# First attention of a four-layer model: keys-by-queries scores for the exponential, values stationary, sums on GpSimd

## What was changed

The unit of work becomes a pair of heads in one sequence (a job), in two halves of 384 and 362 queries, and in each half one step for each of the 6 tiles of keys: 192 steps in all, in one pipeline over all sequences. Nine steps ahead, the scores of 128 queries by 373 keys are made for both heads and reduced to a maximum. In its step they are made again with keys on partitions and queries along the row; a product of 0/1 columns with three bf16 parts of the negated maximum is added in PSUM, and ScalarE takes the exponential, which needs no turn. Three steps later the values (stationary, 64 columns for each head) are multiplied with the probabilities in float32, the two heads in the two halves of one PSUM bank. GpSimd adds the probabilities of the 6 tiles of keys; one product with ones then sums over partitions and spreads the sums, and VectorE takes the reciprocal and scales the outputs, which stand ready for the projection. Projections, maxima, sums, norms, logits and output projections all go through one PSUM bank. The outputs and the accumulators lie where `sh1`, `wvT2` and `wo2` are, so these three weights (4.4 MB) are loaded after the first mixture's results are written. All eight experts of the first mixture are loaded at the start; before, four of them waited for the attention's end (`late`).

```diff
-V0_PARTS = [(0, 0), (0, 1), (1, 0), (0, 2), (1, 1), (2, 0), (1, 2), (2, 1), (2, 2)]
...
+PAIRS = H0 // 2
+JOBS = B * PAIRS
+LEAD, LAG = 9, 3
+STEPS0 = 2 * NT * JOBS
+FIRST0, LAST0 = -15, STEPS0 + 7
+
+def a0_bank(tau):
+    early, late = [], []
+    for i in range(JOBS):
+        at = tau - 2 * NT * i
+        late += [(what, i, half) for what, half, when in
+                 (("k", 0, -15), ("k", 1, -14), ("q", 0, -12), ("q", 1, -11), ("v", 0, -9), ("v", 1, -8)) if at == when]
+    for j in range(2 * JOBS):
+        at = tau - NT * j
+        late += [(what, j, 0) for what, when in (("max", -1), ("sum", 8)) if at == when]
+    for b in range(B):
+        at = tau - 2 * NT * PAIRS * (b + 1)
+        early += [("Y0", b, t) for t, when in enumerate((-2, -1, 0, 4, 5, 6)) if at == when]
...
+def a0_chunk(j):
+    return (j % 2) * HALF, HALF if j % 2 == 0 else T - HALF
+
+def a0_keys(kt):
+    return LAST if kt == NT - 1 else P
...
+        duo = psum("duo", 2, 512)
+        turn = [Ring(nc, ctx, f"turn{i}", duo[:, i, :]) for i in range(2)]
+        accs = [Ring(nc, ctx, f"accs{i}", psum(f"accs{i}", 512)) for i in range(2)]
+        pair_s = Ring(nc, ctx, "pair_s", duo)
...
@@ TensorE
-                def scores(u):
-                    t, hd = divmod(u, H0)
-                    ring, r0 = wide[u % 2], DH0 * (hd % 2)
-                    opened(ring)
-                    for half in range(2):
-                        ins = mm(ring.t[:, half, 0:SC], qT[r0:r0 + DH0, hd // 2, t * P:(t + 1) * P],
-                                 kT[r0:r0 + DH0, hd // 2, half * SC:(half + 1) * SC])
-                    filled(ring, ins, ("S0", b, u))
...
-                    for k in range(NT):
-                        for x, i in ((pT0, 0), (pT0, 1), (pT0, 2), (pT0r, 0), (pT0r, 1)):
-                            ins = mm(accs[t % 2].t[:, hd * DH0:(hd + 1) * DH0], x[:, u % 3, k, :],
-                                     v0[:, k, i, hd * DH0:(hd + 1) * DH0], k == 0 and x is pT0 and i == 0,
-                                     k == NT - 1 and x is pT0r and i == 1)
...
+            def scores0(p):
+                i, u = divmod(p, 2 * NT)
+                t, half = divmod(u, 2)
...
+                opened(pair_s)
+                for hd in range(2):
+                    rows64 = slice(DH0 * hd, DH0 * hd + DH0)
+                    ins = mm(duo[:, hd, 0:SC], qT0[rows64, i % 3, t * P:(t + 1) * P],
+                             kT0[rows64, i % 3, half * SC:(half + 1) * SC])
+                filled(pair_s, ins, ("S0", p))
+
+            def scores_turned0(s):
+                j, kt = divmod(s, NT)
+                i, (q0, n), m = j // 2, a0_chunk(j), a0_keys(kt)
+                if kt == 0:
+                    moved("max", j, 0)
+                ring = wide[s % 2]
+                opened(ring)
+                for hd in range(2):
+                    rows64 = slice(DH0 * hd, DH0 * hd + DH0)
+                    mm(ring.t[0:m, hd, 0:n], kT0[rows64, i % 3, kt * P:kt * P + m], qT0[rows64, i % 3, q0:q0 + n], True, False)
+                for hd in range(2):
+                    rows64 = slice(DH0 * hd, DH0 * hd + DH0)
+                    ins = mm(ring.t[0:m, hd, 0:n], sel0[rows64, 0:m], mT0[rows64, j % 2, 0:n], False, True)
+                filled(ring, ins, ("ST0", s))
+
+            def values0(s):
...
+                for hd in range(2):
+                    ins = mm(accs[0].t[DH0 * hd:DH0 * hd + DH0, 0:n], v0[0:m, i % 3, kt, DH0 * hd:DH0 * hd + DH0],
+                             pT0[0:m, s % 6, hd, 0:n], kt == 0, kt == NT - 1)
...
+            def sums0(j):
...
+                opened(bank)
+                for hd in range(2):
+                    ins = mm(bank.t[DH0 * hd:DH0 * hd + DH0, 0:n], onesq[:, 0:DH0], acc0[:, j % 2, hd, 0:n])
+                filled(bank, ins, ("sum", j, 0))
...
+            for tau in range(FIRST0, LAST0):
+                early, late = a0_bank(tau)
+                if 0 <= tau < STEPS0:
+                    scores_turned0(tau)
+                if 0 <= tau + LEAD < STEPS0:
+                    scores0(tau + LEAD)
+                through_bank(early)
+                if 0 <= tau - LAG < STEPS0:
+                    values0(tau - LAG)
+                through_bank(late)
...
@@ SyncE
-            late = {"L0": 4, "L1": 5, "L2": 3, "L3": 0}
+            late = {"L0": 0, "L1": 5, "L2": 3, "L3": 0}
...
+                if i == 0:
+                    for g, dst, src in late_list:
+                        sp.dma_start(dst, src).then_inc(loaded[g], 16)
...
@@ GpSimd
+            def sums0(s):
...
+                    ins = pl.tensor_tensor(acc, pT0[0:m, (s - 1) % 6, :, 0:n], pT0[0:m, s % 6, :, 0:n], ALU.add)
+                else:
+                    pl.wait_ge(sums_step, (NT - 1) * j + kt - 1)
+                    ins = pl.tensor_tensor(acc, acc, pT0[0:m, s % 6, :, 0:n], ALU.add)
+                ins.then_inc(sums_step, 1)
...
@@ ScalarE
+                evac(wide[s % 2], ("ST0", s), pT0[0:m, s % 6, :, 0:n], wide[s % 2].t[0:m, :, 0:n], ACT.Exp)
...
@@ VectorE
+                dve.tensor_reduce(pm0[:, j % 2, t, half, :], duo[:, :, 0:SC], AX.X, ALU.max, negate=True)\
+                   .then_inc(pair_s.free, 1)
...
+            def out0(j):
+                (b, c), (q0, n) = divmod(j // 2, PAIRS), a0_chunk(j)
+                see("sum", j, 0)
+                dve.reciprocal(rcp0[:, 0:n], bank.t[:, 0:n]).then_inc(bank.free, 1)
+                moved("sum", j, 0)
+                see("O0", j)
+                dve.tensor_tensor(oT0[b % 2][c][:, q0:q0 + n], accs[0].t[:, 0:n], rcp0[:, 0:n], ALU.mult)\
+                   .then_inc(accs[0].free, 1)
```

More of the change, by code:

```diff
@@ L78, in side_jobs @@
     jobs = []
[L79 to L84, removed]
+    steps_f, steps_a = STREAM[stage]
+    todo = [(steps_a, stage, q, s - (q - 1) * NT) for q in range(1, B)]
+    todo += [(steps_f, "F" + stage[1], q, s - (q + 1) * NT) for q in range(B - 1)]
     for steps, what, q, at in todo:
@@ L110, with __init__ @@
 class Ring:
[L114 to L115 removed]
+    def __init__(self, nc, ctx, name, t):
+        self.t = t
         self.full = ctx.enter_context(nc.semaphore(name + "_full"))
@@ L128, in sem, with psum @@
             return ctx.enter_context(nc.semaphore(name))
-        wide = [Ring(nc, ctx, f"wide{i}", [P, 2, 512]) for i in range(2)]
-        turn = [Ring(nc, ctx, f"turn{i}", [P, 512]) for i in range(2)]
-        accs = [Ring(nc, ctx, f"accs{i}", [P, 512]) for i in range(2)]
+        def psum(name, *shape):
+            return ctx.enter_context(nc.psum_tensor(name, [P, *shape], F32))
+        wide = [Ring(nc, ctx, f"wide{i}", psum(f"wide{i}", 2, 512)) for i in range(2)]
+        duo = psum("duo", 2, 512)
+        turn = [Ring(nc, ctx, f"turn{i}", duo[:, i, :]) for i in range(2)]
+        accs = [Ring(nc, ctx, f"accs{i}", psum(f"accs{i}", 512)) for i in range(2)]
+        pair_s = Ring(nc, ctx, "pair_s", duo)
         h = sb("h", [P, NTT, P])
@@ L224, in build @@
         assert masks_end <= MIXES[0].base
-        o0, oT0 = part(512), part(512, NF, P)
-        v0r = part(NT * 512, 3, 2, 512)
+        sh1_flat = W["sh1"][:, :, :].rearrange("p a b -> p (a b)")
+        acc0 = sh1_flat[:, 4 * TP:4 * TP + 4 * HALF].rearrange("p (r a c) -> p r a c", r=2, a=2)
+        oT0 = [[sh1_flat[:, c * TP:(c + 1) * TP] for c in range(PAIRS)],
+               [W[w][:, :, :].rearrange("p a b -> p (a b)")[:, c * TP:(c + 1) * TP]
+                for w in ("wvT2", "wo2") for c in range(2)]]
         used[0] = 2 * 4096
@@ L416, in mm, with norm_half @@
                 return pe.matmul(o, l, r, start=start, stop=stop)
+            def norm_half(stage, b, half, ring):
+                pe.wait_ge(xn_ready, 2 * norm_count(stage, b) - 1 + half)
+                opened(ring)
+                for j in range(3):
+                    ins = pe.transpose(ring.t[:, j * P:(j + 1) * P], xn[:, b * NT + 3 * half + j, :], ident[:, :])
+                filled(ring, ins, (stage, "norm", b, half))
             def norm_turn(stage, b):
                 for half in range(2):
[L421 to L426, removed]
+                    norm_half(stage, b, half, turn[half])
             def turned(stage, b):
@@ L494, in _, with project0 @@
             pe.wait_ge(loaded["mix0"], n_loads["mix0"])
-            for b in range(B):
-                if b == 0:
-                    norm_turn("A0", 0)
+            bank = accs[1]
+            def project0(what, i, half):
+                b, c = divmod(i, PAIRS)
                 turned("A0", b)
-                n = 0
-                for c in range(3):
-                    ring = wide[n % 2]
-                    opened(ring)
-                    for half in range(2):
[L504 to L517, removed]
-                def scores(u):
-                    t, hd = divmod(u, H0)
-                    ring, r0 = wide[u % 2], DH0 * (hd % 2)
-                    opened(ring)
-                    for half in range(2):
```

(153 more changed lines are left out.)

209 lines of the change are left out of this document (94 added, 115 removed).

## What the kernel has to compute

```python
h = h + _L0_attn_ref(_layernorm(h, axis=-1), L0_attn_w_q, L0_attn_w_k, L0_attn_w_v, L0_attn_w_out, L0_attn_b_out)
...
        HEADS = 8
        DIM_HEAD = 64
...
        q = hidden_states @ w_q
        k = hidden_states @ w_k
        v = hidden_states @ w_v
...
            q = q / jnp.sqrt(jnp.asarray(D, q.dtype))
...
                    s = jnp.einsum('qhd,khd->qhk', qch, kch, precision=HIGHEST)
                    m = jax.lax.stop_gradient(jnp.max(s, axis=-1, keepdims=True))
                    e = jnp.exp(s - m)
                    ev = jnp.einsum('khf,qhk->qhf', vch, e, precision=HIGHEST)
                    return (ev, e.sum(axis=-1), m[..., 0])
...
            return attn @ w_out + b_out
```

## Where the time went without the edit

| | before |
|---|---|
| time, median of 3 runs | 2355.57 us |
| lowest and highest run | 2353.69 and 2355.79 us |
| span of the profiled execution | 2350.5 us |
| mean granted TensorE clock | 0.895 |
| TensorE matmul busy | 1977.5 us (84%) |
| VectorE busy | 1273.2 us (54%) |
| ScalarE busy | 976.4 us (42%) |
| GpSimd busy | 426.0 us (18%) |

### One profiled run, no edit

One profiled execution on the slowest core, in us unless ns is written; L12 is line 12 of the kernel. 1 busy time (PEld: TensorE's weight loads), 2 busy tenths in 40 slices (PEclk: granted clock), 3 DMA queues, 4 the chain that ended last, 5 costly groups with the idle time before them and its releaser, 6 DMA issues. The chain is left out here.

```text
span 2350.5 us, 43245 instructions
## 1 busy us (share of the span) xinstructions
PE 1977.5 (84%) x16022; PEld 1486.0 (63%) x16022; DVE 1273.2 (54%) x3314; ACT 976.4 (42%) x2563; POOL 426.0 (18%) x423
## 2 busy tenths in 40 slices
PE   0699999989989986789995879947957678999997
PEld 0377657757756765767784756636955444569864
DVE  0456556646556655367776357865435433228733
ACT  0355455545545542456663223413632221038700
POOL 2000000000000002432111510003645100014352
PEclk9899989989998997989897969968977789999998
DMA  1300000000000001200101240011221300002211
GB/s 45 130 2 2 1 8 2 2 1 9 2 1 8 2 29 40 54 14 8 35 8 53 57 124 8 8 41 37 71 49 32 112 14 1 5 15 59 57 48 27
DMA packets 83831, 71.68 MB, mean 30 GB/s; under 512 B 13339, under 2 KB 71774, under 8 KB 83244
## 3 DMA queue, kind: packets, MB, share of 16 engines
q1 hardware_dynamic: 73707, 48.58, 6.9%
q0 software_dynamic: 9920, 20.34, 3.8%
HBM read 50.57 MB, written 18.31 MB: 29 GB/s over the span
## 5 line engine op out<-in xcount | busy, mean ns | idle before, releaser
L416 PE MATMUL wide<-shared 128*128 128x128 f32 (+2 forms) x2720 | 629.5, 382 | 25.8 <-ACT shared L1198 18.7
L416 PE MATMUL accs<-shared 128*128 128x64 bf16 (+5 forms) x8522 | 488.2, 212 | 56.0 <-DVE shared L1812 31.1
L416 PEld LDWEIGHTS accs<-shared 128*128 128x128 f16 (+3 forms) x8522 | 459.0, 121 | 70.3 <-DVE shared L1798 22.2
L416 PEld LDWEIGHTS wide<-shared 128*128 128x128 f32 (+1 forms) x2720 | 402.4, 199 | 116.8 <-ACT shared L1198 25.3
L1198 ACT ACTIVATE shared<-wide,nm 128x746 f32<-128x746 f32 (+1 forms) x432 | 290.1, 683 | 64.3 <-DVE nm L1661 28.6
L1270 ACT ACTIVATE shared<-turn 128x384 f16<-128x384 f32 x384 | 169.4, 489 | 305.4 <-PE turn L474 303.4
L1661 DVE TENSOR_REDUCE nm<-wide 128x1 f32<-128x746 f32 x192 | 178.7, 933 | 205.1 <-PE wide L416 205.1
L1114 POOL DMA_INDIRECT shared<-xs,idx x172 | 188.8, 1098 | 488.9 <-issue 190.9
L1138 POOL TENSOR_TENSOR rstd<-ve,nhalf 128x6 f32<-128x6 f32 x35 | 46.8, 1338 | 1261.4 <-DVE ve L1554 1206.8
L474 PEld LDWEIGHTS turn<-ident,shared 128*128 128x128 f32 x1404 | 164.3, 151 | 150.4 <-issue 122.8
L474 PE MATMUL turn<-ident,shared 128*128 128x128 f32 x1404 | 226.3, 300 | 20.6 <-DVE shared L1629 6.6
(11 more groups left out here) (271 smaller groups left out, 2341.1 us busy)
## 6 DMA issues: line engine op xcount, KB each, us to landing
ys<-shared SPq DMA_DIRECT2D x172, 64.0 KB, 1.6
shared<-in_L2w SPq DMA_DIRECT2D x32, 256.0 KB, 5.6
xs<-xn SPq DMA_DIRECT2D x14, 384.0 KB, 2.8
shared<-in_L3w SPq DMA_DIRECT2D x20, 256.0 KB, 5.7
shared<-in_L0w SPq DMA_DIRECT2D x16, 256.0 KB, 4.3
shared<-in_L1w SPq DMA_DIRECT2D x16, 256.0 KB, 4.5
shared<-xs,idx POOLq DMA_INDIRECT x172
w_sh<-in_sh SPq DMA_DIRECT2D x1, 2304.0 KB
```

The lines of the kernel that those rows point to most:

```text
L416: return pe.matmul(o, l, r, start=start, stop=stop)
```

## On the chip

New time over old: 1.0191, so slower.

The changed kernel takes 2398.52 us (median of 4 runs, 2394.07 to 2407.67) where the kernel before took 2354.63 us in the runs beside it. The ratio is 1.0191, with a 95% interval of 1.0167 to 1.0214: 1.9% slower. The forecast was 2270 us, with 2375 as its upper bound. Some executions of a kernel fall into a slower state; every time given from here on is the median of those that did not.

What follows compares the result with a forecast made beforehand. TensorE was taken to bound the first attention: 3.3 us a step made 634 us, and about 45 us of filling, draining and bubbles made 680 us against 770. The forecast was 2270 us, range 2190 to 2375.

Steps and rivals of the forecast that it cites:

- TensorE sets the pace and its bill is about 3.3 us a step: First attention: TensorE bounds the stage; a step of two heads costs 3.3 us, 634 us in all.
- the two heads overlap on the two halves of the array's rows: First attention's scores: heads on different row halves run together, so both score products cost about 1.55 us a step.
- the values overlap in their two column halves: First attention's value products: if the two heads' column halves overlap as well, they cost about 0.75 us a step.
- the other engines stay below TensorE: First attention: GpSimd needs 1.4 us a step on average; VectorE and ScalarE, busy 455 and 397 us, lose work.
- The allowance of 45 us for filling, draining and bubbles: First attention: about 45 us added to the steps' 634 us, giving 680 us against 770.
- The losing case that the forecast named, 2400 us: First attention: value products do not overlap, the shared bank stalls TensorE, a step costs 4.2 us; slower had chance 0.20.

Runs made afterwards that it cites:

- The fastest version: The change with ScalarE copying outputs out, VectorE's scaling and splitting spread over later steps, norms moved and turned maxima earlier: 2252.28 us, ratio 0.9588 to the kernel before.

## Review

### Why the prediction was wrong

The main cause: after every half job (one pair of heads, half of the queries) VectorE works through a serial burst of 5 us, splitting the maxima, taking a reciprocal of up to 384 columns (2.55 us) and multiplying (0.54 us), and only the multiplication gives back the one PSUM bank that TensorE needs for the next values. TensorE waits 89.6 us for that multiplication and 115 us for VectorE in all, and behind 27 of the 29 waits for the multiplication its granted clock is 0.50 to 0.76 over the next 2.5 us. With the same TensorE work, but the outputs copied out by ScalarE and the burst spread over later steps, the kernel took 2294.39 us where the change took 2398.52, and with two further moves 2252.28.

- **That TensorE sets the pace and its bill is about 3.3 us a step: right.** The fastest version, which does all of the change's matmuls, has its stage end at 772.6 us; counted from 100 us that is 673 us, where the forecast had 680. TensorE is busy 630.55 us of it, 3.28 us for each of the 192 steps. The large terms hold too: at full clock the two score products and the small bf16 product take 1.59 us together, from start to start, and the values 0.80, where the forecast had 1.75 and 0.75.
- **That the two heads overlap on the two halves of the array's rows: right, and decisive.** With both heads put on the same rows the kernel took 2623.71 us, 225 us more. A pair of score products takes 0.79 us for both heads and 1.41 us when both lie on the same rows. The Trainium skill, in TensorEngine Tiling (Array Packing), under Key Properties, says that different tiles can load and multiply in parallel; the trace agrees, with these numbers.
- **That the values overlap in their two column halves: right.** Four passes of 384 columns take 0.87 us in the fast stretches, where two projection passes of 384 columns, which take the whole array, take 0.91. No run undid this overlap.
- **That the other engines stay below TensorE, so that it never waits long for them: this step failed.** The forecast compared averages: VectorE was busy 455 us before and would lose work, and GpSimd's 1.4 us a step fits under 3.3. The averages were right (VectorE 394 us in the stage after, one addition 1.8 us), but a buffer is given back by a chain, not by an average. Each half job has one point at which VectorE's work is serial, and the bank behind it is single. The reciprocal could have been sized from the profile before: 8 columns took 193 ns and 2 columns 155 ns, which is 6.3 ns a column and, as an estimate, 2.6 us for 384.
- **The allowance of 45 us for filling, draining and bubbles was too small.** That is the term of the sum that was too low for want of this chain. The stage took 820 us from the same start, about 140 more than forecast. Between the change and the fastest version 147 us went from the stage. TensorE's waits for VectorE fell from 115 to 34 us and those for ScalarE from 18.6 to 4.6, together by 95 us. TensorE's busy time fell by 51 us, from 681.51 to 630.55, for the same matmuls (3514 and 3521 in the record), while the granted clock rose from 0.91 to 0.98. By this count waits are about two thirds and clock one third; these are read from two profiles and were not taken apart by a run.
- **The losing case that the forecast named, 2400 us, came close to what was measured, but by luck.** It had value products that do not overlap, and stalls at the bank which projections share. The values overlap, and the longest waits were for the output bank; those for VectorE's release of the shared bank came to about 9 us.

The two rows of the profile before from which the reciprocal could have been sized (mean ns behind the comma):

```profile
L1667 DVE RECIPROCAL rs<-ssum 128x8 f32<-128x8 f32 x24 | 4.6, 193 | 0.0
L2027 DVE RECIPROCAL rs<-ssum 128x2 f32<-128x2 f32 x24 | 3.7, 155 | 0.0
```

Two rivals were tested. That TensorE's added work is the loss is refuted: changing only the order of VectorE's operations saved 68 us (2330.79 us), and the fastest version beats the kernel before by 4.1% with the scores made twice. That GpSimd's additions hold up VectorE is true but is little of a cost of its own: with most of these additions cut the change gained 63 us, the fastest version 5 us (12 by the ratios). The contention lengthened the burst.

The first form of the explanation, that the output bank alone is to blame, fell as well. With that bank freed early and the splitting put behind the scaling the kernel took 2351.09 us where 2240 was expected, because the next maximum then queued behind the same burst and held the single pair of score banks (66.6 us of waits). Spreading the burst over steps as well took the kernel to 2294.39 us.

What stays open is how the loss divides between the waits and the low clock behind them, since no run changed one without the other. No run gave the outputs a second PSUM bank, which would test the first form directly. And moving norms and turned maxima gained 42 us on top of the spread (36 by the ratios), where 30 were expected; the same two moves alone took 30 us (34 by the ratios) off the change, so by the ratios their gain is about the same in both kernels.

### What to carry to other kernels

Beside each engine's busy share, list for every single-buffered tile the serial chain from the last write to the release, with the durations of its operations, and compare it with the work that the producer has left before it needs the tile again. When a chain is too long, freeing one buffer may not be enough: here VectorE, which works in order, passed the delay on to the next thing it had to give back, and spreading the operations over later steps helped more (2294.39 against 2352.14 us). Where two small products can lie on different rows or columns of the array, count them as one, once a row of a trace has shown the overlap.

### What the runs showed of the hardware

- Eight float32 passes on two row halves took as long as four on one (1.53 and 1.52 us), and in the change four passes, two on each half, took 0.79 us for 373 columns.
- A reciprocal of 384 columns took 2.55 us on VectorE, against 0.56 us for a copy of 384 columns; both read PSUM.
- VectorE's operations on SBUF stretch while GpSimd adds: 6 columns took 931 ns on average (166 with the additions cut), a multiplication of 362 or 384 columns with both inputs in SBUF up to 1.72 us (0.52 to 0.55 on average with the additions cut), while the same multiplication with one input in PSUM kept to 0.53 to 0.56 us. The Trainium skill, in SBUF — State Buffer, section SBUF: two separate sides, says that the two engines share a port pair as an exclusive lock, which a VectorE operation with two SBUF inputs must take against a GpSimd operation that reads SBUF; the trace agrees, with these numbers.
- After TensorE had waited 2.4 us, its granted clock was 0.56 over the next 2.7 us, and two projection passes took 1.65 us where they took 0.91 at a granted clock of 1.00. Behind 2 of 29 such waits the clock stayed at 1.00.
